# Graph kernel: x loaded first in six pieces, edge pairs through ScalarE's queue

## The edit

SyncE now issues x first, without a wait, in five loads of two chunks each; after two pads it issues the last chunk's two parts, which form the sixth piece. The two pair loads are issued from ScalarE's queue after the pad of `raw`. The largest magnitude is reduced in six pieces, and its tile has room for them.

```diff
-X_LOADS = [(0, 4), (4, 7), (7, 9), (9, C)]
+X_LOADS = [(0, 2), (2, 4), (4, 6), (6, 8), (8, 10), (10, C)]
...
-        peak = sb("peak", [P, 6], f32)
+        peak = sb("peak", [P, len(X_LOADS) + 2], f32)
...
-        x_in = [sem("x_in0"), sem("x_in1"), sem("x_in2"), sem("x_in3")]
+        x_in = [sem(f"x_in{n}") for n in range(len(X_LOADS))]
...
         @block.sync
         def _(sp):
 
-            sp.wait_ge(pads, 1)
-            sp.dma_start(raw[0:EFULL, :, :], pairs[0:EFULL * EC, :].rearrange("(p c) two -> p c two", c=EC)).then_inc(pairs_in, 16)
-            sp.dma_start(raw[EFULL:EFULL + 1, 0:EREST, :],
-                         pairs[EFULL * EC:E, :].rearrange("(p c) two -> p c two", p=1)).then_inc(pairs_in, 16)
+            for (lo, hi), arrived in zip(X_LOADS[:-1], x_in):
+                sp.dma_start(xs[:, lo:hi, :], x_rows[:, lo:hi, :]).then_inc(arrived, 16)
             sp.wait_ge(pads, 2)
-            for (lo, hi), arrived in zip(X_LOADS, x_in):
-                full = min(hi, C - 1)
-                sp.dma_start(xs[:, lo:full, :], x_rows[:, lo:full, :]).then_inc(arrived, 16)
             for a, b in TAIL_ROWS:
                 sp.dma_start(xs[a:b, C - 1, :], x[(C - 1) * P + a:(C - 1) * P + b, :]).then_inc(x_in[-1], 16)
...
         @block.scalar
         def _(act):
 
+            act.wait_ge(pads, 1)
+            act.dma_start(raw[0:EFULL, :, :], pairs[0:EFULL * EC, :].rearrange("(p c) two -> p c two", c=EC)).then_inc(pairs_in, 16)
+            act.dma_start(raw[EFULL:EFULL + 1, 0:EREST, :],
+                          pairs[EFULL * EC:E, :].rearrange("(p c) two -> p c two", p=1)).then_inc(pairs_in, 16)
             act.wait_ge(consts, 6)
...
                 (lo, hi), arrived = X_LOADS[n], x_in[n]
-                dve.wait_ge(arrived, 16 if hi < C else 16 + landed(C - 1))
+                dve.wait_ge(arrived, 16 if hi < C else landed(C - 1))
```

More of the change, by code:

```diff
@@ L826, in _ @@
             dve.wait_ge(peak_row, 1)
-            main(dve.tensor_reduce(peak[:, 5:6], ps[:, 7, 0:P], AX.X, ALU.max))
-            main(dve.tensor_scalar(peak_i[:, 0:1], peak[:, 5:6].bitcast(i32), EXPONENT, None, ALU.bitwise_and))
+            main(dve.tensor_reduce(peak[:, len(X_LOADS) + 1:len(X_LOADS) + 2], ps[:, 7, 0:P], AX.X, ALU.max))
+            main(dve.tensor_scalar(peak_i[:, 0:1], peak[:, len(X_LOADS) + 1:len(X_LOADS) + 2].bitcast(i32), EXPONENT, None, ALU.bitwise_and))
             main(dve.tensor_scalar(peak_i[:, 1:2], peak_i[:, 0:1], float(32 << 23), None, ALU.max))
```

## What the kernel has to compute

```python
# layer 0: x (1354, 512), adj (1354, 1354) of 0 and 1, 10000 edge pairs
q = (x[sub] @ Wq.T + bq).reshape(-1, 8, 64)
k = (x[obj] @ Wk.T + bk).reshape(-1, 8, 64)
att = ((q * k).sum(-1) / np.sqrt(64)).T
scores = zeros((8, n, n)).at[:, sub, obj].set(att)
scores = where(adj == 0, -inf, scores); scores[:, di, di] = 1e-07
x = layernorm(x + (softmax(scores, axis=2).sum(axis=0) / 8) @ x)
# layer 1
a = (adj + adj.T) * 0.5 + eye; dinv = a.sum(axis=1) ** -0.5
y = (adj @ (dinv[:, None] * a * dinv[None, :])) @ x
x = layernorm(x + y)
```

## Where the time went without the edit

| what | value |
|---|---|
| time, median of 3 runs | 257.6 us (254.66 to 537.71) |
| the profiled execution's own time | 253.77 us |
| its span | 252.2 us |
| TensorE matmul busy | 197.0 us (78%) |
| VectorE, ScalarE, GpSimd busy | 140.3, 86.0, 94.4 us |
| mean granted TensorE clock | 0.905 |
| chain that ended last, TensorE's share | 59% |
| the same, transfers and SyncE's queue | 10% and 7% |

### Its profile

The page is one execution under the profiler, slowest core; times in us unless marked ns, Lnnn a source line. Parts: engine busy times, 40 slices in busy tenths (PEclk is TensorE's granted clock), DMA queues, the critical chain, the costliest instruction groups (busy, mean ns, idle before and its releaser), DMA issues.

```text
span 252.2 us, 3057 instructions
## 1 busy us (share of the span) xinstructions
PE 197.0 (78%) x872; PEld 88.1 (35%) x872; DVE 140.3 (56%) x329; ACT 86.0 (34%) x132; POOL 94.4 (37%) x107
## 2 busy tenths in 40 slices
PE   0029999989999819999989966126649999999990
PEld 0003444334444303444473422012204444444440
DVE  7788759998904954010560027659464444499223
ACT  5047656885447056220130200200023222156213
POOL 5777777877778777720003007400010000000000
PEclk9999999999999976999977996555958999999997
DMA  5999999950699038000002002801119200024112
GB/s 138 345 383 362 361 281 394 396 127 0 218 314 298 9 114 270 0 0 0 0 3 83 0 0 65 321 5 42 42 50 346 91 0 0 0 83 167 71 56 66
DMA packets 16074, 34.67 MB, mean 137 GB/s; under 512 B 3960, under 2 KB 4086, under 8 KB 16062
## 3 DMA queue, kind: packets, MB, share of 16 engines
q1 hardware_dynamic: 12526, 30.73, 36.1%
q0 software_dynamic: 3536, 3.79, 5.2%
HBM read 25.66 MB, written 8.86 MB: 137 GB/s over the span
## 4 chain that ended last, share of the span: by engine, by line
PE 59%; DVE 12%; DMA 10%; ACT 7%; SPq 7%; issue 3%; DVEq 1%; ACTq 0%
PE ps L631 22%; PE ps L655 14%; PE ps L619 12%; DMA stage<-in_adj_t 6%; SPq L378 5%; DMA stage<-in_adj 3%; PE ps L721 3%; PE ps L746 2%; ACT u L521 2%; PE ps L703 2%; PE ps L730 1%; DVE xs L921 1%; DVE stats L925 1%; ACT xs L542 1%; ACT terms L549 1%
## 5 line engine op out<-in xcount | busy, mean ns | idle before, releaser
L438 POOL DMA_INDIRECT kept<-in_adj_t,at_idx x79 | 80.6, 1020 | 25.5 <-issue 23.8
L655 PE MATMUL ps<-terms,at 128*128 (+1 forms) x242 | 55.5, 392 | 3.6 <-DVE terms L841 2.4
L655 PEld LDWEIGHTS ps<-terms,at 128*128 (+1 forms) x242 | 24.0, 101 | 34.9 <-issue 3.7
L631 PE MATMUL ps<-terms,bm 128*128 128x512 f16 x132 | 32.9, 414 | 1.1 <-DVE slots L995 1.1
L655 PE MATMUL ps<-terms,bm 128*128 (+1 forms) x110 | 26.4, 405 | 6.0 <-DVE terms L870 6.0
L619 PE MATMUL ps<-terms,at 128*128 128x512 f16 x132 | 30.4, 383 | 0.4 <-DVE terms L1178 0.4
L631 PE MATMUL ps<-terms,at 128*128 128x512 f16 x110 | 23.9, 379 | 0.0
L631 PEld LDWEIGHTS ps<-terms,bm 128*128 128x128 f16 x132 | 13.8, 105 | 19.0 <-issue 6.3
L619 PEld LDWEIGHTS ps<-terms,at 128*128 128x128 f16 x132 | 12.9, 99 | 17.0 <-DVE terms L1178 1.3
L655 PEld LDWEIGHTS ps<-terms,bm 128*128 (+1 forms) x110 | 11.4, 103 | 20.9 <-issue 9.4
L603 ACT ACTIVATE terms<-u,dinv_z 128x512 f16<-128x512 f32 x11 | 7.9, 722 | 24.3 <-DVE u L1175 24.2
(11 more groups left out here) (234 smaller groups left out, 229.9 us busy)
## 6 DMA issues: line engine op xcount, KB each, us to landing
work<-in_adj SPq DMA_DIRECT2D x6, 677.0 KB, 13.5
bm<-in_adj_t SPq DMA_DIRECT2D x5, 677.0 KB, 16.5
u<-in_adj_t SPq DMA_DIRECT2D x4, 677.0 KB, 11.0
stage<-in_adj SPq DMA_DIRECT2D x4, 677.0 KB, 8.8
u_rows<-u SPq DMA_DIRECT2D x10, 257.5 KB
x_rows<-xs SPq DMA_DIRECT2D x10, 256.0 KB
xs<-x_rows SPq DMA_DIRECT2D x10, 256.0 KB
out<-xs SPq DMA_DIRECT2D x10, 256.0 KB
```

The costliest lines, as they stand in the source:

```text
L438: pool.indirect_dma_start(out=kept[:, c:c + 1], out_offset=None, in_=adj_flat, in_offset=bass.IndirectOffsetOnAxis(ap=at_idx[:, c:c + 1], ...
L631: m = pe.matmul(ps[:, bass.ds(bank_of(i), 1), :].rearrange("p o d -> p (o d)"), matrix[:, k, bass.ts(i, P)], terms[:, s, k, :], start=(k = ...
L655: m = pe.matmul(ps[:, bank_of(i), :], matrix[:, bass.ds(k, 1), i * P:(i + 1) * P].rearrange("p o n -> p (o n)"), terms[:, s, bass.ds(k, 1) ...
```

## Measured

The edit hardly moved the run time (-0.36%).

| | before | after |
|---|---|---|
| median time | 253.71 us (42 executions) | 252.56 us (42 executions) |
| ratio, after to before | | 0.9964, interval 0.9946 to 0.9981 |
| profiled execution's own time, span | 253.77, 252.2 us | 251.86, 250.3 us |
| mean granted TensorE clock | 0.905 | 0.91 |
| transfers, share of the chain that ended last | 10% | 4% |

The change made the kernel 0.36% faster, 0.9 us; the medians of all executions differ by 1.15 us. The 257.6 us known before the prediction was the median of only three executions; 42 executions of the same kernel have their median at 253.71 us.

The account below looks back on a forecast made before the run. Bound at the start by one serial load stream and VectorE's reading of x, later by TensorE. Loads 1.0 us earlier, cut to about 0.8, took 257.6 us to 256.8, put at 256.0 us, range 252.8 to 258.4.

Parts of the forecast that it names:

- The predicted path: From load stream to second product: rows land 1 us earlier, shortening TensorE's wait; 1.0 us, cut to about 0.8.
- Earlier loads: At the start: x loads can start near 1.1 us instead of 2.16; x, adj_t and adj land about 1 us earlier.
- Late pairs: At the start: pairs land behind x at 4.5 to 5.5 us, not 3.4; TensorE's 17.94 us start stays within half a microsecond.
- The wait shrinks: Before the second product goes on at 51.34 us: rows landing 1 us earlier shorten TensorE's 1.24 us wait for ScalarE.
- the term of 0.2 us: At the first product: its own start cuts the 1.0 us of earlier loads to about 0.8.
- the 0.8 us: Whole gain forecast: 1.0 us of earlier loads, cut to about 0.8 by the product's own start.
- The gathers: Gathers of edge entries begin 1 to 2 us later but cost nothing, as VectorE waited 9.87 us for TensorE after them.
- The level: Whole kernel: from 257.6 us the sum gives 256.8; put lower, at 256.0, for other times of 254.66 and 253.77.
- The slow way that was named: At the start: pairs served after all of x, near 11.8 us; reading ends 6.8 us later, about 263 us; slower 0.04.

## Looking back

### Why the prediction was right in its direction, and wrong in its level and in the size of two steps

The change issues the x loads first on SyncE's queue, in six pieces, and the pair loads on ScalarE's. It made the kernel 0.9 us faster, a ratio of 0.9964 (0.9946 to 0.9981).

**The main cause.** Before, TensorE waited 1.24 us, four matmuls into its second product, for ScalarE to empty a bank, and ScalarE was late because it cast an adjacency row that had just landed. The change lets the rows land 1.3 us sooner (cast at 46.24 us instead of 47.55 us) and makes TensorE start 1.36 us later, and with both the wait is gone: the two products take 53.25 us in one stretch from TensorE's start, where they had taken 55.03 us (17.94 to 72.97 us). The difference, 1.78 us, less the 1.36 us of the later start, leaves 0.42 us in that stage. That the wait is what counts was shown by taking it away alone: with the loads as before and only one row's cast put behind the emptying of the banks, TensorE ran without a break and the kernel took 0.9902 of the time (0.9865 to 0.9939). In the times, the missing wait shows mostly through TensorE's clock: executions with a mean granted clock of 0.899 or less, 11 of 35 before, are gone (0 of 44).

**All kernels.** The times are those of one traced execution each; the last column counts the executions of the kernel whose mean granted TensorE clock was 0.900 or less (for the kernel before, of the 46 with a recorded clock that were timed beside the others).

| kernel | TensorE starts | wait | third product | ratio | clock 0.900 or less |
|---|---|---|---|---|---|
| before | 17.94 us | 1.24 us | 74.52 us | 1 | 13 of 46 |
| changed | 19.30 us | none | 74.10 us | 0.9964 | 0 of 44 |
| changed, pairs back on SyncE's queue | 18.49 us | 1.20 us | 74.73 us | 0.9987 | 6 of 12 |
| before, only the pairs moved | 17.65 us | 1.98 us | 75.97 us | 1.0006 | 6 of 12 |
| changed, four pieces | 19.79 us | none | 73.82 us | 0.9959 | 0 of 12 |
| changed, x read before other pair work | 16.96 us | 1.79 us | 75.18 us | 0.9992 | 9 of 12 |
| before, one row cast later | 17.62 us | none | 71.92 us | 0.9902 | 0 of 6 |
| x read first, and one row cast later | 17.07 us | 0.27 us | 71.44 us | 0.9888 | 0 of 6 |

Of the four kernels whose trace has a wait of 1.2 us or more, none is faster than the kernel before by more than the noise, and 34 of their 82 executions have the low mean clock; the four with a wait of 0.27 us or none all gain, and none of their 68 executions has it. The start of the third product orders the ratios only roughly: 1.45 us later than before cost 0.06%, and 0.42 us sooner gained 0.36%.

**Where the 0.9 us is.** The predicted path has 0.42 us in the traces, less than the 1.00 us by which TensorE's 21st matmul stood apart (24.90 and 23.90 us) in the traces of the kernel before and of that kernel with one row cast later, which do the same up to there. The second part was not foreseen. With VectorE's reading put first, TensorE waited 1.79 us, and behind it the granted clock fell to 0.64 between 51 and 54 us (weight loads 0.43 us apart: the 1.2 GHz level); the last 106 matmuls of the second product took 25.03 us instead of 23.34 us. The two traces with this fall have a mean granted clock of 0.899, the six without it 0.904 or more. By that mark 11 of the first 35 of the 46 executions of the kernel before had 0.899 or less; they averaged 255.2 us, the other 24 averaged 253.2 us. Of 44 executions of the changed kernel none had it, and they averaged 252.7 us. So executions that no longer fall to the lower clock are worth about 0.4 us of the 0.9 us, by an estimate: the 31 of the 35 under 255.5 us, which the ratios compare, average 253.58 us, and 253.20 us without those of the low clock. That the untraced ones lost it in this same place is inferred from the traced ones, not shown.

The other 0.5 us are not shown to be the 0.42 us of the stage. Between executions of the same mean clock the two kernels hardly differ: at 0.905, 253.58 us before (16 executions) and 253.54 us after (18); at 0.904, 252.45 us (8) and 252.30 us (16). What the changed kernel has more of is executions at a high mean clock: ten of its 44 had 0.910 to 0.917 and averaged 251.7 us, and none of the 35 before had. So nearly all of the gain goes with the clock, and why the changed kernel gets the high one more often stays open. The two traces show one place where it is decided. Behind the same wait of 6.03 us TensorE resumed at 93.67 us before and at 93.25 us after, and its next 50 matmuls took 13.29 and 12.41 us; the granted clock from 94 to 108 us was 0.84 and 0.92. These 0.88 us and shorter stretches of the kind further on make up most of the 1.9 us between the two profiled spans.

The Trainium skill, "TensorE: Matmul & The Clock Gate", section "Wait — 56ns, not 53.3ns?", has matmuls of 512 columns start 426.7 ns apart cold and 215.7 ns apart warm. By that figure, the traces agree: 0.43 us in the slow stretch, and 23.34 us for 106 matmuls, 0.22 us each, out of it.

**Earlier loads: right.** It said that x, adj_t and adj would land about 1 us sooner. x was issued at 1.04 us instead of 2.16 us, the first column of adj_t was cast at 13.86 us instead of 14.85 us, and the last row of adj ahead of the banks 1.31 us sooner.

**Late pairs: too small.** It put their landing at 4.5 to 5.5 us, and TensorE's start within half a microsecond of before. VectorE had them at 6.25 us, and TensorE started 1.36 us later. The cause is x ahead of them in the transfer engines, not ScalarE's queue: with the pairs moved alone and x issued 0.54 us behind them, they were used from 3.44 us. The Trainium skill, "DMA: Bandwidth & Descriptors", section "Issuing engines are not separate DMA queues", says that transfers issued by ScalarE, SyncE or GpSimd run on the same 16 transfer engines and interleave. The trace agrees: another queue did not keep 78 KB of pairs from landing 2.9 us later.

**The wait shrinks: right, but for another reason in the main.** The prediction let 1.0 us of earlier loads shorten a 1.24 us wait and took off 0.2 us for the product's own start. The wait fell to nothing, but chiefly because TensorE came 1.29 us later to the point where it had waited: it went on there at 51.23 us instead of 51.34 us. So the term of 0.2 us measured 1.36 us, and the 0.8 us measured 0.42 us at the third product. An early start does not help by itself either: in the kernel in which TensorE started at 16.96 us the wait was 1.79 us, and it took 0.9992 of the time of before.

**The gathers: right that they cost nothing.** They began 2.9 us later, not 1 to 2 us, and ended 3.2 us later (VectorE used them from 113.86 us instead of 110.62 us), and VectorE still waited 5.33 us for TensorE behind them.

**The level: wrong.** The step that failed is the number from which the sum was taken: 257.6 us, the median of three executions that spread from 254.66 us to 537.71 us. 42 executions have their median at 253.71 us, so 256.0 us with a lower end of 252.8 us lay too high, and the measured 252.56 us fell 0.24 us below the range. Taking off 0.8 us for the nearer of the times at hand, 253.77 us, would have given 253.0 us. The sum itself, 0.8 us off, is close to the 0.9 us measured, but in part by luck: the path it was added up from gave 0.42 us in the traces, and the clock, which it did not have, the rest.

**The slow way that was named** (pairs served only after all of x, near 11.8 us) did not come: they were used from 6.25 us.

### What to carry to other kernels

Where an engine waits between two long stretches of work, ask first who makes it wait and whether that work can stand behind: one row's cast moved behind the emptying of six banks was worth 1.0% here, the whole new load order 0.36%. An earlier start into a wait that something else ends bought nothing here (0.9992 of the time with a wait of 1.79 us), and behind the longer wait TensorE's clock fell. A small transfer that others need first goes ahead of the large ones in time; another queue did not protect it here. And take the level from many executions before adding a sum of under 1 us to it: the median of three lay 3.9 us off that of 42.

### What the runs showed of the hardware

- Behind waits of 1.79 and 1.98 us, with matmuls for over 30 us ahead of them, the last 106 matmuls of the second product took 25.03 us, and TensorE's granted clock fell (to 0.64 from 51 to 54 us in the first of the two traces). Behind waits of 1.24, 1.20 and 0.27 us they took 23.34 us in all three traces. Yet of twelve executions of the kernel with 1.79 us three kept a mean clock of 0.904, and 13 of 46 of the kernel with 1.24 us had 0.900 or less, so the length of the wait alone does not decide it.
- 78 KB of pairs issued 0.34 us behind the first x load were used from 6.25 us; issued 0.54 us ahead of it, from 3.44 us.
- The return to full clock did not follow the start of the work. After the next long wait, the changed kernel with four pieces resumed at 93.02 us and had its matmuls 0.43 us apart until 98.5 us; the kernel before resumed at 93.67 us and was at full rate from 98.3 us; the changed kernel resumed at 93.25 us and was at full rate from 96.2 us. Of the 0.65 us that the kernel with four pieces had gained until then, 0.26 us were left behind its 50 matmuls (106.53 instead of 106.79 us) and nothing at the end.
